# Merging the opening stage with the delta rule, and filler products in TensorE's long waits

**Trace summary.** How to read it: one execution, slowest core, us unless ns; L and a number is a source line. 1 busy time by engine, 2 the same in 40 slices (tenths; PEclk the granted TensorE clock), 3 DMA queues, 4 the chain that set the end, 5 groups by cost and what they waited for, 6 DMA issues and landing times. The chain is left out here.

```text
span 1102.7 us, 26101 instructions
## 1 busy us (share of the span) xinstructions
PE 969.9 (88%) x10729; PEld 656.9 (60%) x10745; DVE 656.0 (59%) x1072; ACT 500.7 (45%) x1354; POOL 440.6 (40%) x517
## 2 busy tenths in 40 slices
PE   3767999999999999999999789979987999599987
PEld 1444567656765676567656658854474666356654
DVE  3146877897789778977897752011123666464442
ACT  1256667767676767666767640021101333222221
POOL 1344567566756675667566522020004221014000
PEclk9788999999999999999999999989995999799998
DMA  2000000000000000000000010040009920119993
GB/s 73 22 11 11 16 18 10 14 16 18 9 15 17 18 9 15 15 19 9 14 16 10 4 63 18 1 153 0 1 12 294 266 69 1 34 58 277 266 252 106
DMA packets 53046, 62.01 MB, mean 56 GB/s; under 512 B 5120, under 2 KB 45504, under 8 KB 52928
## 3 DMA queue, kind: packets, MB, share of 16 engines
q1 hardware_dynamic: 51072, 56.67, 19.0%
q0 software_dynamic: 768, 2.62, 0.8%
q10 hardware_dynamic: 1088, 1.05, 0.3%
HBM read 57.97 MB, written 2.36 MB: 55 GB/s over the span
## 5 line engine op out<-in xcount | busy, mean ns | idle before, releaser
L497 PE MATMUL psum<-arena 128*128 128x128 f32 (+2 forms) x2048 | 218.6, 255 | 13.4 <-DVE arena L961 7.7
L497 PEld LDWEIGHTS psum<-arena 128*128 128x128 f32 (+2 forms) x2048 | 194.0, 159 | 53.5 <-issue 32.6
L491 PE MATMUL psum<-arena 128*128 128x512 f32 x384 | 184.1, 610 | 13.2 <-POOL arena L1070 8.2
L916 DVE SCALAR_TENSOR_TENSOR arena<-psum,arena 128x1016 f32<-128x1016 f32 x144 | 180.3, 1252 | 13.6 <-ACT arena L848 12.3
L1078 POOL TENSOR_TENSOR arena<-arena 128x512 f32<-128x512 f32 x64 | 81.2, 1270 | 167.2 <-ACT arena L810 88.8
L491 PEld LDWEIGHTS psum<-arena 128*128 128x128 f32 x384 | 68.2, 194 | 74.9 <-issue 65.9
L1113 POOL TENSOR_TENSOR arena<-arena 128x1024 bf16<-128x1024 f32 x48 | 89.5, 1893 | 1.3
L818 ACT ACTIVATE arena<-psum 128x128 f32<-128x128 f32 x256 | 66.7, 274 | 26.4 <-PE psum L587 25.9
L510 PEld LDWEIGHTS psum<-arena 32*32 32x32 f16 x4096 | 35.0, 89 | 68.2 <-issue 61.2
L1513 ACT ACTIVATE arena<-psum 128x1024 f32<-128x1024 f32 x32 | 32.8, 1026 | 82.7 <-PE psum L1455 82.7
L965 DVE TENSOR_TENSOR arena<-arena,psum 128x512 f32<-128x512 f32 x64 | 43.3, 676 | 42.7 <-PE psum L497 42.7
(11 more groups left out here) (227 smaller groups left out, 1719.6 us busy)
## 6 DMA issues: line engine op xcount, KB each, us to landing
arena<-in_e_gate SPq DMA_DIRECT2D x16, 768.0 KB, 16.0
arena<-in_e_up SPq DMA_DIRECT2D x16, 768.0 KB, 17.8
arena<-in_e_down SPq DMA_DIRECT2D x16, 768.0 KB, 18.4
arena<-in_x SPq DMA_DIRECT2D x2, 1024.0 KB, 8.8
arena<-in_wk SPq DMA_DIRECT2D x16, 128.0 KB, 2.2
arena<-in_wq SPq DMA_DIRECT2D x16, 128.0 KB, 2.2
arena<-in_wv SPq DMA_DIRECT2D x16, 128.0 KB, 2.2
arena<-in_wo SPq DMA_DIRECT2D x4, 512.0 KB, 5.6
```

What stands on the lines that cost most here:

```text
L491: last = nc.tensor.matmul(cols(dst, n), w[:, k, :], hT[:, k, n * HALF:(n + 1) * HALF], start=(k == 0), stop=(k == KD - 1))
L497: last = nc.tensor.matmul(dst[:, b, :], lhs(b), rhs(b), start=True, stop=True)
L916: nc.vector.scalar_tensor_tensor(conv[:, :, shift:], src[:, :, :P - shift], taps[:, 3 - shift:4 - shift], conv[:, :, shift:], ALU.mult, AL ...
```

**Starting point.**

- median of three runs: 1109.33 us (1108.75 to 1110.88)
- profiled execution: 1104.52 us, span 1102.7 us
- PE, busy share of the span: 969.9 us, 88%
- DVE, ACT, POOL, busy: 656.0, 500.7, 440.6 us
- opening block, from the trace: 0 to 42.7 us
- delta rule alone, head 0's front stage: 43.3 to 76 us
- PE busy, 0 to 40 us in steps of 5: 0, 0, 0.55, 4.48, 2.79, 5.00, 5.00, 2.48 us
- PE busy and granted clock, 40:45, 45:50, 50:55, 55:60, 60:70: 0 at 0.50; 4.35 at 0.50; 5.00 at 0.88; 1.43 at 0.80; 6.16 at 0.59
- 730:740: 5.79 of 10 us, clock 0.52
- 820:830, 830:840, 840:850, 850:860: 3.52, 5.81, 8.82, 9.73 of 10 us; clock 0.80, 0.50, 0.50, 0.66
- 940:950, 950:960, 960:970: 7.58, 2.77, 7.60 of 10 us; clock 0.83, 0.79, 0.70
- 690:730, 750:820, 860:940, 970:1050: clock 1.00

**Computes.**

```python
# part 1: gated delta rule, 16 heads of 128, on xn = layernorm(x)
h = rmsnorm(xn, ln1_w)
q, k, v = [silu(causal_conv4(h @ w)) for w in (wq, wk, wv)]    # q and k L2-normed
g = -exp(a_log) * softplus(h @ wfa @ wfb + dt_bias)            # decay, per token and head
beta = sigmoid(h @ wb)
S = S * exp(g_t);  S = S + beta_t * k_t (v_t - k_t S);  o_t = q_t S      # over 128 tokens
xa = xn + (rmsnorm(o, o_norm_w) * silu(h @ wga @ wgb)) @ wo
h2 = rmsnorm(xa, ln2_w)
x = x + xa + (silu(h2 @ w_gate) * (h2 @ w_up)) @ w_down
# part 2: attention of 8 heads over the 256 features against ctx, on layernorm(x), added to x
# part 3: 64 experts, the 4 best of each token and a shared one, on layernorm(x), added to x
```

**Modification.**

`build_prepare`, with a block of its own, becomes `prepare`: its instruction lists are put at the head of the delta rule's lists, in one block, and the barrier and the semaphore clearing between them go. x is loaded in four pieces. The transpose and the copies of hT and the first low-rank products go by halves. Head 0's key projection comes ahead of the small products for the decay, and the decay's elementwise work comes after head 0's key convolution; ScalarE runs it between the key's silu and the query's first tap.

`keep_busy` puts n float32 products of 128x128 by 128x512 on TensorE, with the constant table as both operands, into a PSUM bank that nobody reads before it is overwritten. There are 86 of them: 19 in the opening, 19 in head 0's front stage, 12 in the MLP block (the last 4 after its last product), 36 in the cross attention (6 and 6 around the first transpose of ctx, 10 among the first scores, 6 in the last batch, 8 after the last product).

```diff
+def keep_busy(nc, fixed, dst, n):
+
+    consts = fixed["consts"]
+    for _ in range(n):
+        nc.tensor.matmul(dst, consts[:, 0:P], consts[:, 0:HALF], start=True, stop=True)
...
-def build_prepare(nc, a, fixed, room, ps):
+def prepare(nc, a, fixed, room, ps, sem):
...
+    def sync(sp):
+        rows = a["x"].rearrange("b t d -> t b d")
+        for i in range(B // 2):
+            sp.dma_start(x_sb[:, 2 * i:2 * i + 2, :], rows[:, 2 * i:2 * i + 2, :]).then_inc(x_in[i], 16)
+        sp.dma_start(consts, a["consts"]).then_inc(c_in, 16)
...
+    def scalar(act):
+        act.wait_ge(w_in, W_ALL)
+        nc.scalar.activation(ea, alog, ACT.Exp).then_inc(ea_made, 1)
+        for n in range(2):
+            half = slice(n * HALF, (n + 1) * HALF)
+            act.wait_ge(hT_done, n + 1)
+            for k in range(KD):
+                nc.scalar.activation(hT[:, k, half], hps[:, k, half], ACT.Copy, scale=ln1[:, k:k + 1]).then_inc(hT_made, 1)
+        act.wait_ge(lowf_done, 1)
+        nc.scalar.activation(lowf, fps, ACT.Copy).then_inc(lowf_made, 1)
+        act.wait_ge(lowg_done, 1)
+        nc.scalar.activation(lowg, gps, ACT.Copy).then_inc(lowg_made, 1)
+
+    def scalar_decay(act):
...
+    def tensor(pe):
+        pe.wait_ge(c_in, 16)
+        keep_busy(nc, fixed, fps[:, HALF:2 * HALF], 8)
+        pe.wait_ge(w_in, W_ALL)
+        ident = const("ident")
+        for j in range(3):
+            nc.tensor.transpose(tps[:, j, :], taps[0:64, j, :], ident[0:64, 0:64]).then_inc(taps_done, 1)
+        keep_busy(nc, fixed, fps[:, HALF:2 * HALF], 5)
+        for b in range(B):
+            if b > 1:
+                keep_busy(nc, fixed, fps[:, HALF:2 * HALF], 1)
+            pe.wait_ge(h_made, b + 1)
+            for k in range(KD):
+                last = nc.tensor.transpose(hps[:, k, b * P:(b + 1) * P], hn[:, b, k * P:(k + 1) * P], ident)
+            if b % (B // 2) == B // 2 - 1:
+                last.then_inc(hT_done, 1)
+        for w, dst, done in ((wfa, fps, lowf_done), (wga, gps, lowg_done)):
+            for n in range(2):
+                pe.wait_ge(hT_made, KD * (n + 1))
                 for k in range(KD):
+                    last = nc.tensor.matmul(dst[:, n * HALF:(n + 1) * HALF], w[:, k, :],
+                                            hT[:, k, n * HALF:(n + 1) * HALF], start=(k == 0), stop=(k == KD - 1))
+            last.then_inc(done, 1)
+
+    def tensor_small(pe):
...
         o_step, ro_made = sem("onorm_step"), sem("ro_made")
+        taps_copied = sem("taps_copied")
+        prep = prepare(nc, a, fixed, early_room, ps, sem)
         block = ctx.enter_context(nc.Block())
...
+            prep["sync"](sp)
             load(wk, "wk", 0, wk_in)
...
+            prep["tensor"](pe)
             pe.wait_ge(fixed_made, 4)
+            keep_busy(nc, fixed, cols(pd, 1), 2)
+            pe.wait_ge(prep["lowg_made"], 1)
...
                         pe.wait_ge(wv_in, 16 * h + 16)
+                        pe.wait_ge(prep["decay_in"], 2)
                         if front:
...
                     k_proj()
+                    if not middle:
+                        prep["tensor_small"](pe)
                 if middle:
...
                     k_T(0)
+                    if not middle:
+                        keep_busy(nc, fixed, cols(pd, 0), 5)
                 if middle:
...
                 if front:
+                    if not middle:
+                        keep_busy(nc, fixed, cols(pd, 0), 6)
                     q_T(0)
+                    if not middle:
+                        keep_busy(nc, fixed, cols(pd, 0), 3)
                 if solve:
...
                 if front:
+                    if not middle:
+                        keep_busy(nc, fixed, cols(pd, 0), 3)
                     kk()
...
         def _(act):
+            prep["scalar"](act)
+
             def squares(n, t):
...
                     nc.scalar.activation(halves(v16), halves(vp[other]), ACT.Copy).then_inc(v16_made, 1)
-                if front:
+                def k_tap0():
                     act.wait_ge(kproj_done, f + 1)
-                    act.wait_ge(small_made, f + 1)
+                    if middle:
+                        act.wait_ge(small_made, f + 1)
+                    else:
+                        act.wait_ge(taps_copied, 1)
                     need(act, kp_made, f)
                     nc.scalar.activation(halves(conv_k), halves(pa), ACT.Copy, scale=small[other][:, 7:8]).then_inc(ktap0_made, 1)
+
+                def q_tap0():
                     act.wait_ge(qproj_done, f + 1)
...
                     nc.scalar.activation(halves(conv_q), halves(pb), ACT.Copy, scale=small[other][:, 3:4]).then_inc(qtap0_made, 1)
+
+                def k_silu():
                     act.wait_ge(kconv_made, 3 * f + 3)
                     nc.scalar.activation(halves(conv_k), halves(conv_k), ACT.Silu).then_inc(ksilu_made, 1)
+
+                if front and middle:
+                    k_tap0()
+                    q_tap0()
+                    k_silu()
+                    k_squares(0)
+                elif front:
+                    k_tap0()
+                    k_silu()
+                    prep["scalar_decay"](act)
+                    q_tap0()
                     k_squares(0)
...
         def _(dve):
+            prep["vector"](dve)
+
             def tap(conv, src, taps, tap0_made, conv_made, x, shift):
...
                     k_tap(3)
+                    if not middle:
+                        prep["vector_decay"](dve)
                 if middle:
...
         def _(pool):
+            prep["gpsimd"](pool)
             mh = mhalf.broadcast_to([P, B])
...
             nc.gpsimd.memset(halves(z7[1]), 0.0).then_inc(fixed_made, 1)
+            pool.wait_ge(prep["c_in"], 16)
             nc.gpsimd.tensor_copy(id16, ident).then_inc(fixed_made, 1)
...
                     pool.nop(nofuse=True)
-                    nc.gpsimd.tensor_copy(small[other], heads[:, f, :]).then_inc(small_made, 1)
+                    if middle:
+                        nc.gpsimd.tensor_copy(small[other], heads[:, f, :]).then_inc(small_made, 1)
+                    else:
+                        pool.wait_ge(prep["taps_made"], 3)
+                        nc.gpsimd.tensor_copy(small[other][:, 0:HT_G], heads[:, f, 0:HT_G]).then_inc(taps_copied, 1)
+                        pool.wait_ge(prep["g_made"], 1)
+                        pool.wait_ge(prep["sb_made"], 1)
+                        nc.gpsimd.tensor_copy(small[other][:, HT_G:HT], heads[:, f, HT_G:HT]).then_inc(small_made, 1)
                 if tail:
...
             for b in range(B):
+                if b % HB == 0:
+                    keep_busy(nc, fixed, ps[:, 5 * HALF:6 * HALF], 2)
                 pe.wait_ge(h2_made, b + 1)
...
                     last.then_inc(h2T_done, 1)
+            keep_busy(nc, fixed, ps[:, 3 * HALF:4 * HALF], 4)
             pe.wait_ge(w_in, 48)
...
                     last.then_inc(down_done, 1)
+            keep_busy(nc, fixed, ps[:, 7 * HALF:8 * HALF], 4)
...
             pe.wait_ge(fixed_made, 9)
+            keep_busy(nc, fixed, val, 6)
             ctx_T(0)
+            keep_busy(nc, fixed, val, 6)
             for u in range(4):
                 scores(0, u)
+                keep_busy(nc, fixed, val, 2)
             maxima_T(0)
+            keep_busy(nc, fixed, val, 2)
             for b in range(B):
...
                     scores(b + 1, 0)
+                else:
+                    keep_busy(nc, fixed, bank(0), 2)
                 scores_T(b, 0, 1)
...
                     ctx_T(b + 1)
+                else:
+                    keep_busy(nc, fixed, bank(0), 2)
                 scores_T(b, 1, 0)
...
                     scores(b + 1, 3)
+                else:
+                    keep_busy(nc, fixed, bank(0), 2)
                 values(b, 1, 0)
...
                 values(b, 1, 1)
+            keep_busy(nc, fixed, bank(0), 8)
...
         after_prepare = base.at
-        prep = Room(arena, after_prepare)
-        clear_semaphores(nc, build_prepare(nc, a, fixed, prep, ps))
         fixed["o_all"] = base.take(H, TOK)
...
         wo = Room(arena, ARENA - H * D).take(H, D)
-        clear_semaphores(nc, build_delta(nc, a, fixed, base, Room(arena, ARENA - H * D), ps, wo, wo_in))
+        clear_semaphores(nc, build_delta(nc, a, fixed, Room(arena, after_prepare), base, Room(arena, ARENA - H * D), ps, wo, wo_in))
         assert base.at <= ARENA - H * D
```

More of the change, by code:

```diff
@@ L171, in build_prepare @@
     zps = ps[:, 7 * HALF:7 * HALF + 2 * B * H].rearrange("p (s b h) -> p s b h", s=2, b=B)
[L173 to L198, removed]
-                for k in range(KD):
[L200 to L266, removed]
-            for k in range(KD):
[L268 to L299, removed]
-                    for k in range(KD):
-                        last = nc.tensor.matmul(dst[:, n * HALF:(n + 1) * HALF], w[:, k, :],
```

(101 more changed lines are left out.)

**Effect.** Slower: a run takes 0.69% more time than it did.

The changed kernel takes 1115.34 us (median of 20 runs, 1104.76 to 1120.62) beside 1108.13 us for the kernel before on the same chip (20 runs): a ratio of 1.0069, 95% interval 1.0048 to 1.0091. It is slower by 0.5 to 0.9%. The median stands near the top of the forecast range of 1100 to 1117 us. The profiled execution was one of the shorter ones: 1110.26 us, span 1108.5 us, mean granted clock 0.986 against 0.955 before. TensorE runs warmer and is busier (1022.2 us, 92%), and the kernel is slower.

A forecast was written before the change was run, and what follows sets the result against it. TensorE at full clock was taken as the bound over most of the span, the change acting only at stage edges. Gains and filler delays summed to about 1 us slower than 1109.3; forecast 1110 us, range 1100 to 1117.

The forecast's parts named there:

- The sign: Whole kernel: about 1 us slower than 1109.3; chances faster 0.38, same 0.22, slower 0.40.
- The merged block gains 1 to 3 us in the opening.: Opening and head 0: fillers eat most of the merged block's gain, leaving 1 to 3 us gained.
- The first gate product runs warm, 2 us.: MLP block: first gate product warm at 736.2 us instead of cold, about 2 us gained.
- The start of the cross attention loses 3 us, the barrier's 2.4 in it.: Cross attention start: fillers push the first batch from 841.7 to about 851 us, warmth returns 6.6: 3 us lost.
- The eight fillers at its end cost up to 3 us, less 1 us for a warm last batch.: Cross attention end: eight fillers hold the router back by up to 3 us; the warm last batch gives 1 us.
- The strongest way to the other side: Decay chain and barriers do not wait for fillers, opening's gain reaches head 1 whole: near 1101 us; faster 0.38.

**Why the prediction was right in sign and range, and too small in size.**

The forecast was 1110 us, about 1 us slower than the kernel before, in a range of 1100 to 1117 us; measured were 1115.34 us, 0.69% above the kernel before. The range held near its upper end. The sign is not much of a success: a sum of 1 us and the chances given, 0.40 for slower and 0.38 for faster, hardly chose a side.

**The main cause.** The change merges the opening with the delta rule in a new order, which makes the kernel faster (which part of it does was not separated), and adds 86 filler products, which cost more than the merge gives. With no filler at all the changed kernel was 0.6% faster than the kernel before (ratio 0.9941, 0.9903 to 0.9979); with them it is 0.7% slower. The largest single cost is shown by removing it and by adding it: twelve fillers stand behind the last useful product of two blocks (4 after the MLP, 8 after the cross attention), and the next block starts on every engine only when TensorE is through with them. The wait from the last useful end to the next block's start grew from 0.25 to 2.95 us and from 0.27 to 4.50 us, 6.9 us in all. With these twelve removed from the changed kernel the waits were 0.25 and 0.27 us again, and the time was that of the kernel before (ratio 1.0007, 0.9971 to 1.0043, instead of 1.0069). With the twelve alone added to the kernel before, it became slower by 0.59% (0.32 to 0.86%; the two medians stand 1.0% apart).

**The other costs.** Single executions with all fillers and with none compare as follows. The opening's and head 0's 38 cost 6.2 us when head 0 is done, of which 5.5 are left when head 1 is done. The 22 at the cross attention's start cost 2 us and the six in its last batch 0.3. The eight inside the MLP block save 2.3 us. With the 6.9 us this makes 12.4 us, where the medians differ by 14.0. One point is open. Removing the opening's 19 fillers alone also brought the time back to that of the kernel before (ratio 0.9994, 0.9969 to 1.0019), but its trace shows only 2.4 us of that at head 0 and 1.1 at the MLP block. The opening's fillers may thus cost more than that one execution shows.

**"The merged block gains 1 to 3 us in the opening."** Right as far as it can be seen: head 0 is done 2.6 us earlier. The MLP block starts 1.7 us earlier, but executions with the same instructions up to there differ by over 4 us, so this number could have come out otherwise. The reason given was right too, that fillers eat most of the gain: with no filler anywhere, head 0 is done 8.8 us earlier than before. Removing only the opening's 19 fillers gave 2.4 us at head 0; by difference, head 0's own 19 cost another 3.8 us (67.3 less 63.5), each good to about 1 us.

**"The first gate product runs warm, 2 us."** Right: the block's last store comes 2.2 us earlier relative to its start. Four of these fillers stand in a gap of 3.5 us ahead of a long dense stretch; TensorE waits there for ScalarE, and ScalarE for the DMA of a weight. The first gate product starts 16.1 us into the block with and without them, so nothing was delayed. The block's eight inner fillers alone shortened it from 103.8 to 101.5 us.

**"The start of the cross attention loses 3 us, the barrier's 2.4 in it."** The term was too small: it was 4.7 us, 2.7 at the barrier and 2.0 in the first batch. The mis-sized part is the delay. The forecast moved the batch by 9.3 us, the barrier's share in it; measured from the MLP's last useful work it moved by 11.2 us, 2.7 at the barrier and 8.5 by the 22 fillers in the block. What the full clock gave back was right, 6.5 us against 6.6. Without the 22, and all else as changed, the cross attention took 2.2 us less.

**"The eight fillers at its end cost up to 3 us, less 1 us for a warm last batch."** This step failed in size: it was 4.2 us at the barrier, and the last stretch gave nothing. The fillers take 7.1 us, and only VectorE's own work behind the same last product, 2.9 us of it, covers them. In the last batch, where two fillers stand in each wait for ScalarE, 1.7 us of fillers replace waits of some 1.2 us, so that it took 13.8 us warm against 13.5 us partly cold. These last two terms are off by 1.7 and 2.6 us. They are most of the distance between the forecast sum (about +1 us) and the spans' difference of +5.8 us; 0.5 us more came in the router and the experts, where the code is the same. The medians differ by 7.2 us; the interval of the ratio comes to 5.3 to 10.1 us, and what lies between 5.8 and 7.2 is not settled.

**The strongest way to the other side,** barriers that do not wait for fillers and a full gain in the opening, near 1101 us, is refuted in its first half by the waits of 2.95 and 4.50 us: a block's end waits for products that nobody reads. The gain in the opening, its second half, is what the kernel shows once all fillers are out: it is 8.8 us ahead of the kernel before when head 0 is done and 9.0 us when head 1 is, and takes 1101.37 us in all.

**What to carry to other kernels.**

A filler costs what it takes (0.86 us warm, twice that cold) unless TensorE would have idled that long anyway, and it must end before the data it waits beside: count it against the gap in the timeline. Never put one behind the last useful product of a block that ends in a barrier; what follows is held back on all engines, and the wait for the next data makes the clock fall again (0.50 from 965 to 968 us, behind the eight fillers). It pays where the gap is a sure wait and a long dense stretch follows (8 fillers, 2.3 us in the block, though too little to show in the whole time); before short dependent products, at 0.5 us of clock each, the delay is larger than the gain. And test a structural change without its fillers: here the merge with its new order was worth 0.6% alone and the fillers cost 1.3%.

**What the runs showed of the hardware.**

TensorE can be busy all the time and still lose its clock. After, it was busy 5.00 of 5 us from 45 to 50 us, behind 24 products of 16 columns, and the granted clock of that stretch was 0.66. Two fillers and the key projection right ahead of the small products, at the full clock (1.00 from 35 to 40 us), did not prevent it. The query projection took 5.26 us where the key projection, the same size, had taken 3.60.

The clock also differs between executions of the same instructions. The kernel after and the one without end fillers are the same up to the MLP block. In windows of head 1 (busy us and instructions of PE, PEld, DVE, ACT, POOL, then the granted clock, DMA share, GB/s), the kernel after:

```profile
95.00:100.00 5.00, 3.51 (x45) 1.76 (x46) 2.24 (x4) 3.24 (x14) 0.00 (x0) 0.72 0.00 0
100.00:105.00 5.00, 3.40 (x56) 3.13 (x56) 1.26 (x3) 2.72 (x3) 2.70 (x2) 0.84 0.02 3
105.00:110.00 5.00, 4.23 (x31) 3.83 (x30) 3.20 (x5) 3.30 (x6) 4.50 (x6) 0.50 0.00 2
```

and the one without end fillers:

```profile
95.00:100.00 5.00, 3.08 (x77) 1.76 (x74) 2.58 (x5) 3.23 (x14) 0.00 (x0) 1.00 0.00 0
100.00:105.00 5.00, 2.80 (x32) 2.51 (x32) 1.34 (x3) 2.85 (x4) 3.05 (x2) 1.00 0.01 3
105.00:110.00 5.00, 4.90 (x31) 3.46 (x32) 3.63 (x6) 2.71 (x5) 4.41 (x8) 1.00 0.01 2
```

From head 1's mask product on GpSimd to head 2's it took 38.1 us in the first and 34.9 us in the second; one execution kept the full clock (1.00, 2.4 GHz), the other fell to the half (0.50). That is 3.2 us by chance, and the last batch of the cross attention showed another 3 in a kernel with fillers in the MLP block only.

This step from head 1 to head 2 took 34.9, 38.1 and 38.1 us in the three kernels with all fillers up to there, 38.8 and 34.9 us in the two with none, 36.5 and 38.9 us in the two of the old order. From head 2's mask product to the start of the MLP block all eight executions took 577.7 to 578.4 us. So most of the spread of the MLP's start comes from this one step. It also hid part of the change: at head 1 the kernel after was 3.5 us ahead of the kernel before (102.2 against 105.7), at head 2 only 1.9.

Of the clock the Trainium skill, "TensorE: Matmul & The Clock Gate", Part 1, says that "the default state is throttled, and activity releases the throttle", and that how many products one and the same kernel runs cold is run-variable; these traces agree, as far as the same instructions of head 1 ran at 0.50 in one and at 1.00 in the other.

The stretch from the router to the end varied too, from 145.2 to 153.1 us in the profiled executions, with the same instructions there; why was not tested. Differences of a few microseconds between single executions of this kernel therefore say nothing unless they are read at an edge.
